# Sandwich layer on eight cores: the last three FFNs moved behind the last attention values

**Trace summary.** The page is one execution under the profiler, slowest core; times in us unless marked ns, Lnnn a source line. Parts: engine busy times, 40 slices in busy tenths (PEclk is TensorE's granted clock), DMA queues, the critical chain, the costliest instruction groups (busy, mean ns, idle before and its releaser), DMA issues.

```text
span 1748.8 us, 27142 instructions; the slowest of 8 cores (1736.4 to 1748.8 us)
## 1 busy us (share of the span) xinstructions
PE 1688.6 (97%) x8325; PEld 774.0 (44%) x8491; DVE 970.6 (55%) x1756; ACT 654.1 (37%) x845; POOL 312.7 (18%) x950
## 2 busy tenths in 40 slices
PE   5899999999999999999999999999999999999996
PEld 2444444444444444444444444444444444444442
DVE  3557775555523455555555666675665555545553
ACT  3343333333323433433343434344434334424331
POOL 0321111111100111121112222222222121111111
PEclk9999999999999999999999999999999999999998
DMA  9989888965422245544455465677545354435332
GB/s 289 257 206 275 226 224 229 243 163 148 118 90 58 59 103 128 147 108 123 110 147 119 124 177 134 184 211 207 160 133 126 107 133 114 109 86 117 79 97 70
DMA packets 356112, 259.69 MB, mean 148 GB/s; under 512 B 280641, under 2 KB 313793, under 8 KB 351874
## 3 DMA queue, kind: packets, MB, share of 16 engines
q1 hardware_dynamic: 308498, 182.24, 44.4%
q10 hardware_dynamic: 47472, 75.72, 12.8%
HBM read 122.63 MB, written 67.11 MB: 108 GB/s over the span
## 4 chain that ended last, share of the span: by engine, by line
PE 89%; DMA 3%; issue 2%; DVE 2%; SPq 2%; ACT 1%; POOL 1%; ACTq 0%; DVEq 0%; another core or an unknown queue 0%; POOLq 0%
PE O L445 26%; PE S L426 25%; PE F L470 12%; PE S L359 12%; PE F L393 6%; PE O L393 6%; PE F L474 2%; DMA wst<-wk 1%; DMA wst<-wv 1%; DMA hT<-h 1%; PE X L458 1%; PE O L379 1%; SPq L799 1%; PE F L379 0%; SPq L859 0%
## 5 line engine op out<-in xcount | busy, mean ns | idle before, releaser
L426 PE MATMUL S<-hT,Gq 128*128 128x512 bf16 (+3 forms) x2269 | 464.6, 361 | 3.0 <-ACT SA L783 1.1
L445 PE MATMUL O<-V,PT 128*128 128x512 bf16 x2076 | 463.7, 379 | 1.9
L783 ACT ACTIVATE SA<-S,cq 128x512 f32<-128x512 f32 (+3 forms) x288 | 185.9, 651 | 536.8 <-PE S L426 503.2
L426 PEld LDWEIGHTS S<-hT,Gq 128*128 128x128 bf16 x2304 | 221.1, 98 | 246.7 <-issue 1.6
L445 PEld LDWEIGHTS O<-V,PT 128*128 128x128 bf16 x2112 | 206.3, 98 | 249.6 <-issue 0.9
L470 PE MATMUL F<-W,h2T 128*128 128x512 bf16 x980 | 228.6, 383 | 5.4 <-issue 3.7
L359 PE MATMUL S<-hT,M 128*128 128x512 bf16 x1004 | 229.8, 379 | 3.0 <-ACT Gst L751 2.0
L619 DVE TENSOR_REDUCE st<-SA 128x1 f32<-128x512 f32 (+3 forms) x288 | 174.1, 633 | 64.0 <-ACT SA L783 57.0
L734 ACT ACTIVATE h<-xr,stA 128x1024 bf16<-128x1024 f32 x60 | 74.4, 1240 | 241.7 <-DVE junk L554 222.4
L792 ACT ACTIVATE P<-SA,st 128x1280 bf16<-128x1280 f32 (+13 forms) x104 | 142.3, 1369 | 56.6 <-DVE st L628 56.6
L639 DVE BATCH_NORM_STATS2 st<-O 128x6 f32<-128x512 f32 x64 | 44.6, 696 | 203.4 <-PE O L445 203.2
(11 more groups left out here) (118 smaller groups left out, 1243.0 us busy)
## 6 DMA issues: line engine op xcount, KB each, us to landing
xr<-x SPq DMA_DIRECT2D x128, 512.0 KB, 4.9
y<-xr ACTq DMA_DIRECT2D x64, 512.0 KB, 2.7
g_scr<-Gst ACTq DMA_DIRECT2D x64, 256.0 KB, 3.4
Gq<-g_scr SPq DMA_DIRECT2D x64, 256.0 KB, 3.1
v_scr<-V ACTq DMA_DIRECT2D x8, 1024.0 KB, 8.3
h_scr<-hT SPq DMA_DIRECT2D x8, 1024.0 KB, 7.5
hT<-h_scr ACTq DMA_DIRECT2D x8, 1024.0 KB, 4.9
V<-v_scr ACTq DMA_DIRECT2D x8, 1024.0 KB, 7.1
```

The lines of the kernel that those rows point to most:

```text
L426: mm = t.matmul(out=SR[(j + 2) % 3][:, 0:wd], lhsT=Gq[:, (i % 3) * 1024 + dc * 128:(i % 3) * 1024 + (dc + 1) * 128], rhs=hT[:, sl * 4096 + ...
L445: mm = t.matmul(out=O[:, hh * 512:(hh + 1) * 512], lhsT=PT[:, (i % 2) * 4096 + blk * 128:(i % 2) * 4096 + (blk + 1) * 128], rhs=V[:, sl * ...
L783: s.activation(out=SA[:, c * 512:c * 512 + wd], in_=SR[(j + 2) % 3][:, 0:wd], func=AF.Abs, bias=cq[:, seq * 32 + tile:seq * 32 + tile + 1] ...
```

**Old kernel.**

| what | value |
| --- | --- |
| time, median of 3 (lowest to highest) | 1747.43 us (1746.83 to 1747.66) |
| profiled execution: its own time | 1750.38 us |
| profiled execution: span of the slowest core | 1748.8 us |
| spans of the 8 cores | 1736.4 to 1748.8 us |
| granted TensorE clock of the cores, mean | 0.992 to 0.997 |
| TensorE matmul busy | 1688.6 us (97%) |
| VectorE, ScalarE, GpSimd busy | 970.6, 654.1, 312.7 us |
| share of TensorE in the chain that ended last | 89% |

**Computes.**

```python
x = x + layernorm(attn(layernorm(x)))     # x: 16 x 4096 x 1024, f32
x = x + layernorm(ffn(layernorm(x)))

def attn(x):                              # one head of 1024, causal
    q, k, v = x @ Wq.T + bq, x @ Wk.T + bk, x @ Wv.T + bv
    s = q @ k.T / sqrt(1024)
    w = softmax(where(causal, abs(s), -inf))
    return (w @ v) @ Wo.T + bo

def ffn(x):                               # W quantized to int4
    return x @ quant(W) + bias + (x @ a) @ b      # a: 1024 x 16
```

**Change tried.** The order of the last tiles becomes 29, 7, 30, 31 (before: 6, 30, 7, 31), with small shifts ahead of it. The FFNs of places 61, 62 and 63 all stand behind the last values. The FFN of 61 is summed in S0 and S1, that of 62 in O, that of 63 in F; the last values are summed in F, where they were in O. The last values and the last FFN are made one 512-column half after the other, with a signal after each, and the statistics, the sum, the addition of the shift and the store of the last tile go by halves. VectorE's work on the three tiles is put in a fixed order at the end.

```diff
-BORD += [(1, t) for t in (... 23, 3, 24, 25, 4, 26, 27, 5, 28, 29, 6, 30, 7, 31)]
+BORD += [(1, t) for t in (... 23, 3, 24, 4, 25, 26, 5, 27, 28, 6, 29, 7, 30, 31)]
...
 # tensor_prog
-            for i in range(-1, NB + 2):
+            for i in range(-1, NB):
                 if 0 <= i + 1 < NB:
                     scores(t, i + 1)
-                if 0 <= i - 2 < NB:
+                if 0 <= i - 2 and i < NB - 1:
                     ffn(t, i - 2)
                 if 0 <= i < NB:
                     values(t, i)
+            for i in range(NB - 3, NB):
+                ffn(t, i)
...
+        def ffn_bank(i, hh):
+            if i == NB - 3:
+                return SR[hh][:]
+            return (O if i == NB - 2 else F)[:, hh * 512:(hh + 1) * 512]
+        def values_pair(i):
+            return F if i == NB - 1 else O
...
 # values
-            if i:
+            if i == NB - 1:
+                t.wait_ge(z_d, NB - 3)
+            elif i:
                 t.wait_ge(x1_d, i)
...
+            for h0, h1 in ((0, 1), (1, 2)) if i == NB - 1 else ((0, 2),):
...
 # ffn
-            if i:
+            if i == NB - 3:
+                t.wait_ge(abs_d, CS[NB])
+            elif i > NB - 3:
+                t.wait_ge(x1_d, i + 1)
+            elif i:
                 t.wait_ge(z_d, i)
...
+            for h0, h1 in ((0, 1), (1, 2)) if i == NB - 1 else ((0, 2),):
...
 # vector_prog, behind the loop
+            attn_stats(v, NB - 1)
+            xa_evac(v, NB - 3)
+            attn_out(v, NB - 1)
+            attn_out2(v, NB - 1)
+            xa_evac(v, NB - 2)
+            ffn_out(v, NB - 3)
+            ffn_stats(v, NB - 2)
+            xa_evac(v, NB - 1)
+            ffn_sum(v, NB - 2)
+            ffn_stats(v, NB - 1)
+            ffn_sum(v, NB - 1)
...
 # ffn_sum
+            for hh in range(2):
+                xh = xs(i)[:, hh * 512:(hh + 1) * 512]
+                r = v.scalar_tensor_tensor(out=xh, in0=ffn_bank(i, hh), scalar=sB(i, 50), in1=xh, op0=ALU.mult, op1=ALU.add)
+                if hh or i == NB - 1:
+                    r.then_inc(z_d, 1)
...
 # scalar_prog, behind the loop
+            finish_y(s, NB - 3)
+            finish_y(s, NB - 2)
+            s.wait_ge(cf_d, NB)
+            for hh in range(2):
+                xh = xs(NB - 1)[:, hh * 512:(hh + 1) * 512]
+                s.wait_ge(z_d, NB + hh)
+                s.activation(out=xh, in_=xh, func=AF.Identity, bias=sB(NB - 1, 52), scale=1.0).then_inc(y_d, 1)
...
 # sync_prog, at the end
+            for hh in range(2):
+                sp.wait_ge(y_d, NB + hh)
+                sp.dma_start(out=y_out[seq, tile * 128:(tile + 1) * 128, hh * 512:(hh + 1) * 512],
+                             in_=xs(NB - 1)[:, hh * 512:(hh + 1) * 512]).then_inc(y_st[3], 16)
```

More of the change, by code:

```diff
@@ L86 @@
                          6, 16, 7, 15)]
-BORD += [(1, t) for t in (11, 10, 9, 8, 15, 14, 13, 12, 16, 17, 0, 18, 19, 1, 20, 21, 2, 22, 23, 3, 24, 25, 4, 26, 27, 5, 28, 29,
-                          6, 30, 7, 31)]
+BORD += [(1, t) for t in (11, 10, 9, 8, 15, 14, 13, 12, 16, 17, 0, 18, 19, 1, 20, 21, 2, 22, 23, 3, 24, 4, 25, 26, 5, 27, 28, 6,
+                          29, 7, 30, 31)]
 FIRST = {}
@@ L436, in values @@
                 t.wait_ge(v_ev, NA)
[L437 to L449, removed]
+            for h0, h1 in ((0, 1), (1, 2)) if i == NB - 1 else ((0, 2),):
+                for blk in range(tile + 1):
+                    for p, (lo, hi) in enumerate(pieces(i)):
+                        if blk == lo:
+                            t.wait_ge(pt_tr[i % 2][p], 16 * (pt_use(i, p) + 1))
+                    sl = slot_of(seq, blk // 4)
+                    if seq and blk % 4 == 0 and FIRST[seq, blk // 4] == i:
+                        t.wait_ge(vl_ld[sl], 16)
+                    for hh in range(h0, h1):
+                        mm = t.matmul(out=values_pair(i)[:, hh * 512:(hh + 1) * 512],
+                                      lhsT=PT[:, (i % 2) * 4096 + blk * 128:(i % 2) * 4096 + (blk + 1) * 128],
+                                      rhs=V[:, sl * 4096 + (blk % 4) * 1024 + hh * 512:sl * 4096 + (blk % 4) * 1024 + (hh + 1) * 512],
+                                      start=(blk == 0), stop=(blk == tile))
+                mm.then_inc(pv_d, 1)
         def ffn(t, i):
@@ L467, in ffn @@
                 t.wait_ge(fb4_d, 1)
[L468 to L476, removed]
+            for h0, h1 in ((0, 1), (1, 2)) if i == NB - 1 else ((0, 2),):
+                for dc in range(8):
+                    for hh in range(h0, h1):
+                        t.matmul(out=ffn_bank(i, hh), lhsT=h2T[:, o + dc * 128:o + (dc + 1) * 128],
+                                 rhs=W[:, dc * 1024 + hh * 512:dc * 1024 + (hh + 1) * 512], start=(dc == 0), stop=False)
+                t.wait_ge(xa_ev, i + 1)
+                for hh in range(h0, h1):
+                    mm = t.matmul(out=ffn_bank(i, hh), lhsT=xaT[:, (i % 2) * 128:(i % 2 + 1) * 128],
+                                  rhs=B4[:, hh * 512:(hh + 1) * 512], start=False, stop=True)
+                mm.then_inc(ff_d, 1)
         def vector_prog(v):
@@ L503, in vector_prog @@
                 vector_a(v, *step)
-            for i in range(-1, NB + 2):
+            for i in range(-1, NB):
                 first = i + 1 >= NB or BORD[i + 1][1] < 2
                 early = first or NCH[i + 1] <= 3
-                if 0 <= i - 1 < NB:
+                here = i >= 2 and i < NB - 1
+                if 0 <= i - 1:
                     attn_stats(v, i - 1)
-                    if first and i >= 2:
+                    if first and here:
                         xa_evac(v, i - 2)
                     attn_out(v, i - 1)
-                    if early and not first and i >= 2:
+                    if early and not first and here:
                         xa_evac(v, i - 2)
                     attn_out2(v, i - 1)
[L515 to L519, removed]
-                    ffn_out(v, i - 2)
+                if i + 1 < NB:
+                    row_max(v, i + 1, i - 2 if here and not early else None)
+                if here:
+                    ffn_out(v, i - 2)
+            attn_stats(v, NB - 1)
[9 more added lines that the diff above has]
+            ffn_sum(v, NB - 1)
         def m_evac_v(v, hh):
@@ L638, in attn_stats @@
             v.wait_ge(pv_d, i + 1)
-            v.bn_stats(out=sB(i, 0, 6), in_=O[:, 0:512])
-            v.bn_stats(out=sB(i, 6, 12), in_=O[:, 512:1024]).then_inc(ob_d, 1)
+            v.bn_stats(out=sB(i, 0, 6), in_=values_pair(i)[:, 0:512])
+            if i == NB - 1:
+                v.wait_ge(pv_d, NB + 1)
+            v.bn_stats(out=sB(i, 6, 12), in_=values_pair(i)[:, 512:1024]).then_inc(ob_d, 1)
             v.wait_ge(ob_d, i + 1)
@@ L646, in attn_out @@
             v.wait_ge(or_d, i + 1)
-            v.scalar_tensor_tensor(out=xs(i), in0=O[:], scalar=sB(i, 15), in1=xs(i), op0=ALU.mult,
+            v.scalar_tensor_tensor(out=xs(i), in0=values_pair(i)[:], scalar=sB(i, 15), in1=xs(i), op0=ALU.mult,
                                    op1=ALU.add).then_inc(x1_d, 1)
@@ L655, in attn_out2, with ffn_stats, ffn_sum, ffn_out @@
             v.bn_aggr(out=sB(i, 32, 34), in_=sB(i, 20, 32)).then_inc(xg_d, 1)
-        def ffn_out(v, i):
+        def ffn_stats(v, i):
             v.wait_ge(ff_d, i + 1)
-            v.bn_stats(out=sB(i, 36, 42), in_=F[:, 0:512])
-            v.bn_stats(out=sB(i, 42, 48), in_=F[:, 512:1024]).then_inc(fb_d, 1)
+            v.bn_stats(out=sB(i, 36, 42), in_=ffn_bank(i, 0))
+            if i == NB - 1:
+                v.wait_ge(ff_d, NB + 1)
+            v.bn_stats(out=sB(i, 42, 48), in_=ffn_bank(i, 1)).then_inc(fb_d, 1)
             v.wait_ge(fb_d, i + 1)
             v.bn_aggr(out=sB(i, 48, 50), in_=sB(i, 36, 48)).then_inc(fg_d, 1)
+        def ffn_sum(v, i):
             v.wait_ge(fr_d, i + 1)
-            v.scalar_tensor_tensor(out=xs(i), in0=F[:], scalar=sB(i, 50), in1=xs(i), op0=ALU.mult,
-                                   op1=ALU.add).then_inc(z_d, 1)
+            if i not in (NB - 3, NB - 1):
+                v.scalar_tensor_tensor(out=xs(i), in0=(O if i == NB - 2 else F)[:], scalar=sB(i, 50), in1=xs(i), op0=ALU.mult,
+                                       op1=ALU.add).then_inc(z_d, 1)
+                return
+            for hh in range(2):
[3 more added lines that the diff above has]
+                    r.then_inc(z_d, 1)
+        def ffn_out(v, i):
+            ffn_stats(v, i)
+            ffn_sum(v, i)
         def scalar_prog(s):
@@ L682, in scalar_prog @@
                 scalar_a(s, *step)
-            for i in range(-1, NB + 2):
+            for i in range(-1, NB + 1):
                 if 0 <= i + 1 < NB:
@@ L702, in scalar_prog @@
                     softmax(s, i + 1)
-                if i >= NB - 1:
-                    finish_y(s, i - 2)
+            finish_y(s, NB - 3)
[5 more added lines that the diff above has]
```

(16 more changed lines are left out.)

**Forecast.** TensorE was taken to bound the kernel, with the time decided behind the last values. Gains of 5.0, 0.6, 3.0 and about 1.3 us made 9.9 us, so 1747.4 becomes 1737.5 us, range 1733.5 to 1742 us.

**Outcome.** New time over old: 0.9961, so close to no change.

| what | before | after |
| --- | --- | --- |
| undisturbed executions | 1746.83 to 1749.52 us (6, median 1747.55) | 1740.33, 1741.11, 1742.10 us |
| ratio of these, 95% interval | 1 | 0.9961 (0.9946 to 0.9976) |
| span of the slowest core, profiled execution | 1748.8 us | 1738.8 us |
| spans of the 8 cores | 1736.4 to 1748.8 us | 1731.0 to 1738.8 us |
| granted TensorE clock of the cores, mean | 0.992 to 0.997 | 0.996 to 0.998 |

The other three executions after had the cores of one die at a lower clock; they are left out, and with them the median over all six, 1756.53 us. The ratio puts the gain at 0.0039 x 1747.55 = 6.8 us, with an interval of 4.2 to 9.4 us.

The account below looks back on a forecast made before the run.

Parts of the forecast that it names:

- the outcome of 1740.5 us: Last FFN, behind the wait for the last tile: if the clock still falls, about 3 us are lost, giving 1740.5 us.
- the likeliest case: Kernel end: the clock stays up over the short wait; all gains together 9.9 us, so 1747.4 becomes 1737.5 us.
- Shorter wait for the last h2T: Behind the last values: one more FFN and earlier statistics leave about 2.9 of 7.9 us idle, a gain of 5.0 us.
- The 0.6 us wait for F ahead of the last values: TensorE's wait for the VectorE sum freeing F: goes, since banks are separate and values alternate between O and F; 0.6 us.
- moving whole tiles within the order should by itself cost nothing: From 1450 us on: TensorE waits noticeably only twice, 0.6 and 8.0 us, so reordering tiles by itself costs nothing.
- The last FFN at full clock: Last tile's FFN, behind the wait: takes 4.2 us instead of 7.3 us at 0.58, a gain of 3.0 us.
- I expect the clock to stay up over the short wait: TensorE's wait before the last FFN: the granted clock does not fall, so that FFN takes 4.2 us; worth 3.0 us.
- Halves at the end: After the last FFN: halves save one of two statistics and overlap sums with output, about 1.3 of 9.0 us.
- The feared course: Last tiles: 30 and 31 wait for each other, VectorE's order delays the last h2; about 1752 us; chance of slower 0.04.

**Why the prediction was right, and where it was off.**

The forecast was 9.9 us faster, 1737.5 us in a range of 1733.5 to 1742; the ratio of the undisturbed executions gives 6.8 us, about 1740.7 us. So direction and range were right. It also named the outcome of 1740.5 us, for the case that the clock falls in the shorter wait, and that is what came; the likeliest case had the clock stay up. That the total fits 1740.5 us so closely is partly luck: the new order gave 0.7 us less than forecast, and the end of the kernel 0.6 us more.

**The main cause of the gain is that one more FFN fills the wait in which the last tile's chain runs from its statistics to the transposed h2.** Before, TensorE stood still there for 8.0 us, after for 3.1. With the changed order, banks and halves the same but only this FFN put back ahead of the last values, the wait was 7.5 to 7.8 us again, and 4.4 us of the 6.8 were lost. With the new order alone in the kernel before, the last values ended 0.5 us later. So the move, and not the order, is the gain. The move without the rest of the change was not run.

Term by term, measured on each core from the start of the values of place 51, the last point up to which both programs do the same work, to the end (medians of the eight cores):

- Shorter wait for the last h2T: 5.0 us forecast, 4.2 of it for the FFN and some 0.6 for the statistics of the first half. These make 4.8 us and leave 3.1 us of the 7.9, not the 2.9 us that the forecast counts: a slip of 0.2 us. Measured 7.97 less 3.14, 4.8 us.
- The 0.6 us wait for F ahead of the last values: it went, as forecast, but the separate banks that the forecast gave as the reason were not needed for it, since with the new order alone it went too. The step that "moving whole tiles within the order should by itself cost nothing" failed in size: two small tiles now follow each other, and the FFN between them waits 0.15 us for F and 0.58 us for xaT, which its last two matmuls read. The gain of 0.6 us and the new waits of 0.7 us cancel. The page before could not show this: a wait that the old order did not have has no row. But that no slack is left can be worked out ahead: in the trace before (core 0), an FFN ends at 1698.1 us and the next one first writes F at 1702.4 us, 4.3 us later, while the values of tile 3 and the scores of tile 4 take up 1.7 and 2.3 us of TensorE's time.
- The last FFN at full clock: 3.0 us forecast. This is the step that failed. The FFN took 4.3 us on one core and 5.9 to 7.2 us on the other seven, where before it took 5.7 to 7.2 us; in the median the term gave about 0.2 us. "I expect the clock to stay up over the short wait" was an assumption that no row bore. With 13 matmuls that nobody reads in the wait and nothing else changed, the clock stayed at 1.00, the FFN took 4.3 us on all eight cores, and the stretch, 289.6 us before and 282.9 us after, fell to 280.6 us: 9.0 us less than before, close to the forecast. So it is the standstill that costs, not the end of the kernel as such. The Trainium skill, "TensorE: Matmul & The Clock Gate", Part 1, describes this gate: the array gets either half or full clock, half is the idle state, and activity releases it. The traces agree: on core 3 the last FFN's first eight matmuls by W took 1.9 us with the wait filled and 3.6 us without.
- Halves at the end: 1.3 us forecast from the last FFN's end to the end, 1.9 us measured (8.8 to 6.9). Without the halves this part took 8.4 us, so the halves gave 1.5 us of it; the other 0.4 us was a gap before the last sum that also vanished without them, and stays unexplained.

The sum of what was measured: 4.8 + (0.6 - 0.7) + 0.2 + 1.9 = 6.8 us, as over the whole stretch.

The feared course, in which tiles 30 and 31 hold each other up and all three FFNs run at half clock (1752 us), did not come: on core 1, TensorE waited for nothing between the new waits at place 51 and the last h2T.

**What to carry to other kernels.**

Work that is independent of the last chain belongs behind the last large product, into the wait that the chain leaves, with banks of its own so that nothing ties it to the chain; here one FFN moved so was worth 4.4 us. What then remains of the wait counts twice if it lowers TensorE's clock for the work behind it: here the last 3.1 us cost 2.3 us on top, and filling them with matmuls that nobody reads brought that back. Making the wait shorter, from 8.0 to 3.1 us, had brought back only 0.2 us of what the clock costs. A change of a few microseconds at the end is best measured on each core from a point up to which both programs do the same work: the starts scatter by 8 to 11 us between cores, the stretch from there to the end by 1.6 us before and by 3.0 us after, and with the wait filled by 0.2 us.

**What the runs showed of the hardware that was not expected.**

A wait of 3.1 us was enough to lower the granted clock, on seven of eight cores in one execution, and not at a fixed point: on core 3 and three others it fell within the wait (core 3: 0.89 over it, then 0.58), on core 1 and two others only once the FFN had begun (core 1: 1.00 over the wait, then 0.72), on core 0 not at all (1.00 and 1.00). Nor did a longer wait cost clearly more: the last FFN took 6.6 us in the median behind 3.1 us of wait, 6.0 us behind 3.7 us (the last tile made whole again) and 6.8 us behind 8.0 us (before). The level is full or half, 2.4 or 1.2 GHz, so 0.72 means that the FFN ran partly at each. The Trainium skill, "TensorE: Matmul & The Clock Gate", Part 1, says that the gate's monitor runs freely and does not start with the kernel, so that where the clock changes varies; the difference between the cores after the same wait fits that, and no run here tests it. The clock's falling at different points is also what makes the last FFN (4.3 to 7.2 us), and with it the whole stretch, scatter by 3 us between the cores of one execution.
